# One order for another on GpSimd, ScalarE, VectorE and TensorE in a small vision tower

### Which function is being tuned?

```python
h = patches(x) @ W.T + b; h = concat([cls, h]) + pos_enc      # 64 images x 37 tokens x 256
u = layernorm(h)
xt = layernorm(u) * ln_w + ln_b;  x_prev = shift xt by one token
K, V = (xt*mk + x_prev*(1-mk)) @ Wk.T, (xt*mv + x_prev*(1-mv)) @ Wv.T
R = sigmoid((xt*mr + x_prev*(1-mr)) @ Wr.T)
S_t = S_{t-1} * sigmoid(decay) + K_t                          # scan over tokens
h = h + u + (R * (S*exp(first) + K) * V) @ Wo.T
u2 = layernorm(h)
# blockwise FP4: each block of 16 scaled by max|x|/6, rounded to the FP4 grid, scaled back
gate, up = fp4(u2) @ fp4(w_gate).T, fp4(u2) @ fp4(w_up).T     # inner size 704
h = h + fp4(silu(gate) * up) @ fp4(w_down).T
```

### What was edited?

No operation is added or taken away but idle products of TensorE, and a few operations change engine. GpSimd takes dequant(5), back_by_m(9), dequant(11), round_by_m(14), dequant(13) and back_by_m(15) from VectorE, and VectorE takes round_by_m(3), back_by_m(5), back_by_m(12), back_by_m(14) and dequant(15). TensorE's `keep_busy` calls become 1 at the very beginning and 8 ahead of leave_rest(3, 1), instead of 5 ahead of project(0, 'r') and 2 behind turn_x(0); mix_out(2) moves behind turn_x(0). ScalarE's table load for Silu moves from before weights_rest(1, 0) to before gate(0, 0). The lists of all four engines are also reordered. The order in which the PSUM banks are given out is kept. The diff, cut to its core:

```diff
@@ -387,38 +387,39 @@
       scale_unit(nc.gpsimd, pool, u)
 
   constants()
+  positions()
   dequant(0)
-  positions()
   ln1_small(0)
   round_by_m(1)
   ln1_small(1)
+  dequant(1)
   ln1_small(2)
-  dequant(1)
   back_by_m(2)
   dequant(2)
-  round_by_m(3)
   back_by_m(3)
   dequant(3)
   ln3_small(0)
   back_by_m(4)
   ln3_small(1)
-  back_by_m(5)
+  dequant(5)
   ln3_small(2)
   dequant(7)
+  back_by_m(9)
   dequant(8)
+  dequant(9)
   round_by_m(10)
-  dequant(9)
   back_by_m(11)
+  dequant(11)
   back_by_m(10)
+  round_by_m(12)
   dequant(10)
-  round_by_m(12)
-  back_by_m(12)
+  round_by_m(13)
   dequant(12)
-  round_by_m(13)
-  back_by_m(14)
+  round_by_m(14)
   back_by_m(13)
+  dequant(13)
   round_by_m(15)
-  dequant(15)
+  back_by_m(15)
   dequant(17)
 
         @block.scalar
@@ -596,63 +597,63 @@
   norm(0)
   residual(0)
   affine(0)
-  own_part(0, 0)
-  magnitude(2)
   scale_weights(2)
   norm(1)
   residual(1)
+  own_part(0, 0)
+  magnitude(2)
   own_part(0, 1)
+  receptance(0)
   norm(2)
   residual(2)
-  receptance(0)
+  weights_out(1, 0)
   affine(1)
   affine(2)
+  weights_out(1, 1)
   own_part(1, 0)
   own_part(1, 1)
   magnitude(3)
+  receptance(1)
   magnitude(4)
   weights_rest(0, 0)
+  weights_rest(1, 1)
+  weights_rest(1, 0)
   weights_rest(0, 1)
-  weights_out(1, 0)
-  weights_out(1, 1)
-  receptance(1)
-  silu_table()
-  weights_rest(1, 0)
-  magnitude(5)
-  weights_rest(1, 1)
+  weights_out(2, 0)
   x_norm(0)
   keep_residual(0)
-  weights_out(2, 0)
   weights_out(2, 1)
   weights_out(3, 0)
   magnitude(6)
   weights_rest(2, 0)
   weights_out(3, 1)
+  magnitude(5)
   weights_rest(2, 1)
   weights_rest(3, 1)
   x_out(0)
   x_norm(1)
   x_rest(0)
   weights_rest(3, 0)
+  silu_table()
+  gate(0, 0)
   magnitude(7)
-  gate(0, 0)
   keep_residual(1)
   gate(0, 1)
   down_out(3)
   x_norm(2)
   down_out(1)
+  magnitude(9)
   x_out(1)
   gate(0, 2)
   x_rest(1)
   magnitude(8)
   down_out(2)
-  magnitude(10)
-  magnitude(9)
   gate(1, 0)
   magnitude(11)
+  magnitude(10)
+  down_out(0)
   x_out(2)
   gate(1, 1)
-  down_out(0)
   x_rest(2)
   gate(1, 2)
   magnitude(12)
...
@@ -855,12 +856,12 @@
 
   block_max(0)
   block_scale(0)
+  others()
   block_inverse(0)
   scaled(0)
   magic(0)
   round_by_m(0)
   back_by_m(0)
-  others()
   block_max(1)
   block_scale(1)
   block_inverse(1)
@@ -872,44 +873,45 @@
   magic(1)
   block_max(3)
   block_scale(2)
+  block_scale(3)
   embed_stats(1)
+  embed_mean(1)
   block_inverse(2)
-  embed_mean(1)
   embed_variances(1)
+  back_by_m(1)
   scaled(2)
-  back_by_m(1)
+  block_inverse(3)
+  embed_stats(2)
+  embed_mean(2)
+  block_max(4)
+  embed_variances(2)
+  block_max(5)
   mix(0, 0)
-  embed_stats(2)
   magic(2)
-  embed_mean(2)
-  block_scale(3)
-  embed_variances(2)
+  mix(0, 1)
   round_by_m(2)
-  block_max(4)
-  mix(0, 1)
   block_scale(4)
-  block_max(5)
+  block_scale(5)
+  scan(0)
   block_inverse(4)
-  block_inverse(3)
-  scaled(4)
-  scan(0)
   sum_and_key(0)
   scaled(3)
+  scaled(4)
   times_value(0)
   mix(1, 0)
+  magic(3)
   mix(1, 1)
-  magic(3)
   times_receptance(0)
-  block_scale(5)
+  round_by_m(3)
+  magic(4)
+  scan(1)
   block_inverse(5)
-  scaled(5)
-  scan(1)
   mixing_stats(0)
+  sum_and_key(1)
   mixing_mean(0)
   mixing_variance(0)
-  sum_and_key(1)
   times_value(1)
-  magic(4)
+  scaled(5)
   times_receptance(1)
   round_by_m(4)
   block_max(6)
@@ -917,94 +919,92 @@
   block_inverse(6)
   scaled(6)
   mixing_stats(1)
-  magic(5)
   mixing_mean(1)
   round_fused(6)
+  back_fused(6)
   mixing_variance(1)
-  back_fused(6)
   dequant(6)
+  dequant(4)
+  magic(5)
   round_by_m(5)
-  dequant(4)
   block_max(7)
+  back_by_m(5)
+  block_scale(7)
   mixing_stats(2)
-  block_scale(7)
   block_inverse(7)
   mixing_mean(2)
   scaled(7)
-  dequant(5)
+  hidden(0, 0)
   mixing_variance(2)
+  block_max(9)
+  block_scale(9)
   round_fused(7)
-  hidden(0, 0)
+  block_inverse(9)
   back_fused(7)
-  block_max(9)
+  scaled(9)
   hidden(0, 1)
-  block_scale(9)
+  block_max(8)
   block_max(10)
-  block_max(8)
-  block_scale(10)
-  block_inverse(9)
   block_scale(8)
-  block_inverse(10)
+  magic(9)
   block_inverse(8)
-  scaled(10)
+  round_by_m(9)
   scaled(8)
   hidden(0, 2)
-  scaled(9)
+  block_scale(10)
   block_max(11)
   magic(8)
   block_scale(11)
+  block_inverse(10)
+  block_inverse(11)
   round_by_m(8)
-  block_inverse(11)
+  scaled(11)
...
@@ -1206,36 +1206,36 @@
       last.then_inc(done, 1)
 
   warm()
+  keep_busy(1, "wt", 0, 0)
   embed(0)
   turn_weights(0)
   embed(1)
   turn_z(0)
   embed(2)
   leave_rest(0, 0)
-  leave_rest(0, 1)
-  keep_busy(5, "wt", 1, 0)
   project(0, 'r')
+  turn_weights(1)
+  project(0, 'k')
   turn_z(2)
   turn_z(1)
-  project(0, 'k')
-  turn_weights(1)
+  leave_rest(0, 1)
+  leave_rest(1, 0)
   project(0, 'v')
   project(1, 'r')
   project(1, 'k')
   mix_out(0)
-  leave_rest(1, 0)
+  leave_rest(1, 1)
   project(1, 'v')
-  leave_rest(1, 1)
   turn_weights(2)
   turn_weights(3)
+  leave_rest(2, 0)
   mix_out(1)
-  leave_rest(2, 0)
   leave_rest(2, 1)
-  mix_out(2)
   leave_rest(3, 0)
+  keep_busy(8, "wo", 2)
   leave_rest(3, 1)
   turn_x(0)
-  keep_busy(2, "dt", 1)
+  mix_out(2)
   leave_x_rest(0)
   gate_up(0, 0)
   gate_up(0, 1)
...
```

More of the change, by code:

```diff
@@ L664, in _ @@
             gate(2, 2)
+            h_out(0, 2)
             h_out(0, 1)
-            h_out(0, 2)
+            keep_residual(2)
+            magnitude(15)
             h_out(1, 0)
-            magnitude(15)
             magnitude(16)
             h_out(1, 1)
+            magnitude(17)
             h_out(1, 2)
-            magnitude(17)
             h_out(2, 0)
@@ L675, in _ @@
             h_out(2, 2)
-            keep_residual(2)
         @block.vector
@@ L955, in _ @@
             block_scale(11)
+            block_inverse(10)
+            block_inverse(11)
             round_by_m(8)
-            block_inverse(11)
+            scaled(11)
             back_by_m(8)
-            magic(9)
+            scaled(10)
+            hidden(1, 0)
+            magic(11)
+            block_max(12)
             magic(10)
[L961 to L966, removed]
             round_by_m(11)
             block_scale(12)
+            block_inverse(12)
             hidden(1, 1)
-            block_inverse(12)
+            scaled(12)
             block_max(13)
-            scaled(12)
+            hidden(1, 2)
+            block_max(14)
             block_scale(13)
-            hidden(1, 2)
-            block_inverse(13)
-            block_max(14)
             block_scale(14)
             magic(12)
-            dequant(11)
+            block_inverse(13)
+            block_inverse(14)
             scaled(13)
-            block_inverse(14)
+            scaled(14)
             hidden(2, 0)
-            scaled(14)
+            magic(13)
+            back_by_m(12)
             block_max(15)
@@ L986, in _ @@
             hidden(2, 1)
+            block_inverse(15)
             magic(14)
-            magic(13)
-            round_by_m(14)
             block_max(16)
-            block_inverse(15)
+            scaled(15)
+            hidden(2, 2)
             block_scale(16)
-            hidden(2, 2)
-            scaled(15)
+            block_inverse(16)
+            back_by_m(14)
+            scaled(16)
+            magic(15)
+            dequant(14)
             block_max(17)
[L996 to L999, removed]
             block_scale(17)
-            scaled(16)
-            result(0)
-            back_by_m(15)
             magic(16)
             block_inverse(17)
+            result(0)
             scaled(17)
             round_by_m(16)
+            dequant(15)
             back_by_m(16)
@@ L1245, in _ @@
             turn_x(1)
-            turn_down(2)
             leave_x_rest(1)
             turn_down(0)
+            turn_down(2)
             gate_up(1, 0)
@@ L1257, in _ @@
             gate_up(2, 2)
+            turn_h(0, 2)
             turn_h(0, 1)
-            turn_h(0, 2)
             down(0, 0)
```

### What did one profiled run look like?

One profiled execution on the slowest core, in us unless ns is written; L12 is line 12 of the kernel. 1 busy time (PEld: TensorE's weight loads), 2 busy tenths in 40 slices (PEclk: granted clock), 3 DMA queues, 4 the chain that ended last, 5 costly groups with the idle time before them and its releaser, 6 DMA issues.

```text
span 73.0 us, 1174 instructions; the slowest of 8 cores (71.9 to 73.3 us)
## 1 busy us (share of the span) xinstructions
PE 61.3 (84%) x332; PEld 48.6 (67%) x332; DVE 55.7 (76%) x170; ACT 44.3 (61%) x128; POOL 37.4 (51%) x70
## 2 busy tenths in 40 slices
PE   0991199999999689999979957997999999999920
PEld 0990177688569579998958836775786687575500
DVE  0076842669999997999899969999989999896020
ACT  3303995056689889899896754576657556442300
POOL 5100047024993999649908797830249878432000
PEclk9999999999999999999999999999999999999999
DMA  0999999999600000000000000000000000020201
GB/s 2 266 163 196 298 329 289 367 351 331 241 3 0 0 0 9 13 0 0 0 0 0 0 0 0 9 0 0 0 0 0 0 0 0 0 62 4 62 0 42
DMA packets 2406, 5.55 MB, mean 76 GB/s; under 512 B 440, under 2 KB 1120, under 8 KB 2272
## 3 DMA queue, kind: packets, MB, share of 16 engines
q1 hardware_dynamic: 2256, 5.47, 25.1%
q10 hardware_dynamic: 144, 0.01, 0.1%
HBM read 5.18 MB, written 0.30 MB: 75 GB/s over the span
## 4 chain that ended last, share of the span: by engine, by line
PE 51%; DVE 17%; DMA 10%; ACT 8%; POOL 4%; issue 4%; SPq 1%; DVEq 0%
PE bank L1138 14%; PE bank L1168 11%; DMA patch_t<-in_patches 10%; PE bank L1045 7%; PE bank L1084 4%; POOL ln L335 3%; PE bank L1074 3%; PE bank L1150 3%; DVE gu_nat L714 2%; DVE bank L695 2%; PE bank L1072 2%; PE bank L1076 1%; DVE q_abs L722 1%; ACT own_w L477 1%; ACT q_abs L517 1%
## 5 line engine op out<-in xcount | busy, mean ns | idle before, releaser
L1138 PE MATMUL bank<-gu_t,x_dqt 128*111 128x512 f32 (+3 forms) x54 | 12.6, 380 | 1.3 <-ACT x_dqt L533 1.1
L1045 PE MATMUL bank<-w_t,patch_t 128*111 128x256 f32 (+1 forms) x36 | 11.0, 468 | 3.1 <-DMA patch_t<-in_patches 3.1
L1138 PEld LDWEIGHTS bank<-gu_t,x_dqt 128*111 128x111 f32 (+1 forms) x54 | 8.4, 163 | 4.3 <-ACT x_dqt L533 1.5
L1045 PEld LDWEIGHTS bank<-w_t,patch_t 128*111 128x111 f32 (+1 forms) x36 | 7.3, 209 | 5.7 <-DMA patch_t<-in_patches 3.4
L329 POOL TENSOR_TENSOR gu_nat<-gu_nat,q_scale 128x768 f32<-128x768 f32 (+1 forms) x4 | 5.5, 1384 | 8.0 <-DVE gu_nat L323 7.9
L1168 PE MATMUL bank<-dn_t,h_dqt 128*111 128x256 f32 (+3 forms) x36 | 9.2, 386 | 0.0
L695 DVE TENSOR_REDUCE bank<-gu_nat 128x48 f32<-128x768 f32 (+1 forms) x4 | 3.6, 890 | 6.4 <-DMA gu_nat<-in_w_gate_up 6.4
L1030 PE MATMUL bank<-ident 128*128 128x128 f32 x30 | 5.7, 360 | 2.0 <-POOL cst L344 2.0
L1030 PEld LDWEIGHTS bank<-ident 128*128 128x128 f32 x30 | 5.2, 265 | 2.0 <-POOL cst L344 2.0
L1168 PEld LDWEIGHTS bank<-dn_t,h_dqt 128*111 128x111 f32 (+3 forms) x36 | 5.2, 164 | 2.0 <-issue 1.1
L517 ACT ACTIVATE q_abs<-gu_nat 128x768 bf16<-128x768 f32 (+1 forms) x4 | 3.2, 790 | 5.3 <-DVE gu_nat L714 5.3
(11 more groups left out here) (107 smaller groups left out, 155.7 us busy)
## 6 DMA issues: line engine op xcount, KB each, us to landing
gu_nat<-in_w_gate_up SPq DMA_DIRECT2D x3, 384.0 KB, 8.2
att_t<-in_w_mix SPq DMA_DIRECT2D x1, 1024.0 KB, 10.7
w_t<-in_w_embed SPq DMA_DIRECT2D x2, 384.0 KB, 6.6
dn_nat<-in_w_down SPq DMA_DIRECT2D x1, 704.0 KB, 11.6
patch_t<-in_patches SPq DMA_DIRECT2D x2, 333.0 KB, 7.7
gu_nat<-in_w_gate_up SPq DMA_DIRECT2D x1, 256.0 KB, 8.4
patch_t<-in_patches SPq DMA_DIRECT2D x1, 222.0 KB, 8.4
out<-res SPq DMA_DIRECT2D x2, 96.0 KB
```

Of the source, the lines that this page charges most:

```text
L1045: nc.tensor.matmul(ps[0:n, 0:C], patch_t[:, at:at + n], w_t[:, c, :], start=(c == 0), stop=False)
L1138: last = nc.tensor.matmul(ps[0:n, 0:2 * cn], x_dqt[a][:, j, k, 0:n], gu_t[w][:, k, 2 * c0:2 * (c0 + cn)], start=(k == a == w == 0), stop=( ...
```

### How long did it take before?

| | before |
|---|---|
| time, median of 3 runs | 75.81 us (75.2 to 75.83) |
| the profiled execution's own time | 75.1 us |
| span of its cores, first to last instruction | 71.9 to 73.3 us |
| page shown | core 1, 73.0 us |
| TensorE busy | 61.3 us (84%), 332 instructions |
| VectorE busy | 55.7 us (76%), 170 instructions |
| ScalarE busy | 44.3 us (61%), 128 instructions |
| GpSimd busy | 37.4 us (51%), 70 instructions |
| median granted TensorE clock, die 0 and die 1 | 0.995 and 0.976 of full speed |

### What did the forecast say?

It took VectorE to bound the kernel where the change acts. 75.81 us, +0.25 us for the first transposed x and +0.4 us behind it gave 76.46, say 76.4 us; range 74.9 to 77.2 us.

### Did it help?

Change in run time: +2.5%.

| | before | after |
|---|---|---|
| time, median of 4 runs each | 75.82 us | 77.69 us (77.04 to 78.82) |
| ratio to before, 95% interval | | 1.0246 [1.0163, 1.0329] |
| the profiled execution's own time | 75.1 us | 77.58 us |
| span of its cores | 71.9 to 73.3 us | 73.8 to 75.8 us |
| busy TensorE, VectorE, ScalarE, GpSimd on the page | 61.3, 55.7, 44.3, 37.4 us | 61.6, 56.7, 43.9, 36.9 us |

Of the four runs of each, one of before (79.67 us) and two of after (77.8 and 78.82 us) fell into a slower state of the chip that any kernel can meet; the others, 75.2 to 75.83 us and 77.04 to 77.58 us, lie apart as well. By the interval the slowdown is between 1.6% and 3.3%.

The account below looks back on a forecast made before the run.

Parts of the forecast that it names:

- 0.25 us for the first transposed x: First transposed x: 0.64 us of unit 3's rounding on VectorE, less some 0.4 us by filling gaps, leaves +0.25 us.
- what follows it waits on VectorE's queue, not on TensorE: Behind the first receptance projection: its start about 1.2 us earlier gains nothing, so none of it is counted.
- The first receptance projection 1.2 us earlier: Early stage: with ScalarE's 0.84 us ahead and five idle products gone, it can start about 1.2 us earlier; none counted.
- the rival of 74.6 us: The first projection's 1.2 us carries through and ScalarE follows, about 74.6 us; chance of faster by over 1%: 0.22.
- The extra rounding on VectorE: Unit 3's rounding, on VectorE before the block maximum of the first normed x: 0.64 us on 512 columns.
- the gaps that were to take back 0.4 us: Ahead of the first transposed x: filling gaps takes back some 0.4 us of unit 3's rounding.
- The late part, +0.4 us at the first gate/up product: Third output mixing ahead of x's low part, tile 1's norm later: +0.4 us, passed on by TensorE after 43.45 us.
- the 0.4 us operation that was named: Late stage: tile 1's variance is put behind one more 0.4 us operation, making the norm at 42.59 us later.

Follow-up runs that it names:

- the late part alone: Kernel before up to the last product for group 1's receptance on VectorE and its counterparts, new order with late table load behind; 75.61 us, ratio 1.0046.

### Why was the prediction wrong in its size?

The prediction said 76.4 us: 0.25 us for the first transposed x and 0.4 us for the part behind it, on top of 75.81 us. The changed kernel took 77.69 us.

- **What failed: "what follows it waits on VectorE's queue, not on TensorE", which "leaves +0.25 us for the first transposed x".** It priced VectorE's work and took each operation at the length that it had before. Nothing was allowed for what the new neighbours on VectorE and GpSimd do to each other. Measured, the block maximum of the first normed x came 1.94 us later (counted from tile 0's statistics, the point behind the loads at which the traces are lined up; median of the 8 cores). The kernel before already spoke against the first half: from 26 to 33 us TensorE was busy for 6.78, ScalarE for 6.58 and VectorE for 6.48 of 7 us, and from 23.8 to 34.0 us the chain that ended last ran on TensorE but for about half a microsecond. In the changed kernel VectorE waited 1.38 us for TensorE there.
- **The main cause of the slowdown is one product on GpSimd of two elements per partition, in the first norm of tile 2.** It took 2.10 us in the changed kernel and 0.19 us in the kernel before, because VectorE had begun, 0.13 us ahead of it, a run of six instructions that read SBUF, all but one with two inputs there. The norm of tile 2 came 1.70 us later, and with it its transpose, its affine step and the first value projection, for which VectorE stood idle for 1.38 us; the first product with a value came 1.03 us later. With only two small scales moved so that the run began 0.1 us behind the product, it took 0.19 us and the kernel went from a ratio of 1.0246 to 1.0073 [1.0021, 1.0125]. With the variance of that tile moved back instead, it went to 1.0078 [1.0021, 1.0135].
- **The second cause is the same contention the other way round.** The magic step of unit 4 on VectorE (bf16, one SBUF input, SBUF output) took 1.24 us instead of 0.34 us, beside a GpSimd operation of 1.17 us that had begun 0.13 us ahead of it. With the variance and this step moved back, so with both collisions gone, the kernel took 1.0006 of the time before [0.9963, 1.0049]. The interval overlaps that of the variance alone; the trace separates the two, with the block maximum of the first normed x 0.18 us late instead of 0.54 us.
- The Trainium skill, page "SBUF — State Buffer", section "Who interferes with whom", states that a VectorE instruction with two SBUF inputs contends with a GpSimd instruction that reads SBUF; the same page, section "SBUF: two separate sides", states that of two such contenders the one that starts first has the pair of ports that they share for its whole instruction. That there is such a hold, and in both directions, these traces agree with. In its length they differ: the small product was held through six VectorE instructions, 2.10 us, where the first two together took 0.56 us. Here the measurement decides: what counts is the run of such operations, not the first.
- **The first receptance projection 1.2 us earlier: right, and worth nothing,** as forecast. It came 1.1 us earlier on core 1 by the clock of the trace, and 1.47 us earlier counted from tile 0's statistics (median of the cores). With both collisions gone it was still as early, and the kernel was no faster than before, so the rival of 74.6 us, in which those 1.2 us carry through, did not come about either.
- **The extra rounding on VectorE: about right as a small term.** It took 0.69 us where 0.64 us had been worked out. With both collisions gone the block maximum of the first normed x was 0.18 us late, where +0.25 us had been forecast; the gaps that were to take back 0.4 us were not measured by themselves, so part of the agreement may be luck. Moving that rounding to GpSimd, with the magic step back at its place, made things worse (ratio 1.0282 against 1.0006): two mixes on VectorE took 1.62 instead of 0.71 us beside it.
- **The late part, +0.4 us at the first gate/up product: the size was right, in the changed kernel.** The delay grows from 1.94 to 2.30 us there, and TensorE passes it on to its last product (+2.27 us), as forecast. The variance of tile 1 came 1.43 us after the start of its statistics instead of 1.00 us, which is the 0.4 us operation that was named. GpSimd's power for tile 1's norm took 1.79 us beside VectorE's rescalings, where before the product behind it took 1.61 us beside others. With the late part alone the first gate/up product was 0.70 us late in the trace, but the time rose by 0.46% [-0.02%, +0.95%], which is not clear of zero.
- **Traces and times do not agree in full, and why stays open.** By the traces (median of the cores), TensorE's last product came 2.27 us later in the changed kernel, where the time rose by 1.87 us, and 0.52 us later with both collisions gone, where the time did not rise. One thing acts that way. The time is that of the slowest core, and in the trace of the kernel before core 0 had TensorE's clock at half (1.2 GHz) for 3.4 us at the first gate/up products, behind a stretch in which TensorE was busy for 2.17 of 3.40 us; its last product came 1.4 us later than the median core's. The rows are those of 40.1 to 43.5 and 43.5 to 46.9 us (us, then busy PE, PEld, DVE, ACT, POOL, then the granted clock):

```profile
40.10:43.50 3.40, 2.17 (x15) 1.80 (x15) 2.72 (x6) 2.10 (x9) 3.32 (x3) 1.00 0.02 5
43.50:46.90 3.40, 3.40 (x10) 2.40 (x9) 2.89 (x12) 1.07 (x3) 2.15 (x5) 0.50 0.00 0
```

No core in the trace of any of the changed kernels has that there, and the changed kernel's eight idle calls fill this stretch (TensorE busy for 4.00 of 4.00 us from 40 to 44 us on core 1, 2.77 us before). But it was one core in one trace, the other seven cores of the kernel before kept the full clock with the same gap, and no run changed the idle products alone. So the +0.5 us of the trace may be a real loss that the times hide.
- **The range ended at 77.2 us and the time was 77.69 us.** It had room for the terms that were counted, doubled, and none for a term that was not. The wait that decided it could have been looked for in the kernel before. GpSimd's power of tile 2 took 1.34 us beside a VectorE rounding where it took 0.71 us for tile 0, and a product of one element per partition took 1.61 us, until 0.05 us after two VectorE operations in a row, on the chain that ended last. So small operations on GpSimd already had lengths that depended on their neighbour. The new order put that chain next to a run of two-input operations.

### What carries over to other kernels?

When an order is changed, go through each pair of VectorE and GpSimd operations that will now overlap, and not only through what each engine waits for: an operation's length in the old trace holds only beside its old neighbour. A tiny GpSimd step on the path is at risk whenever VectorE has a run of two-input SBUF operations ahead. Put float32 operations with one input, or ones that read PSUM (TensorE's result memory), where it falls: neither held it here. The margins were thin: the product lost its turn by 0.13 us, and kept it by 0.09 and 0.11 us in two other kernels. Work moved from VectorE to GpSimd can cost more than it frees when it runs beside operations of VectorE that are on the path, as 0.68 us of rounding did here.

### What did the runs show of the hardware?

- A GpSimd product of 74 x 2 elements took 0.19 us by itself or beside VectorE's block maximum, and 2.10 to 2.11 us, on all eight cores, when it began about 0.13 us behind the first of six VectorE instructions in a row. It did not get its turn between two of them, though they are separate instructions.
- A fast bf16 step on VectorE of 0.34 us took 1.24 to 1.28 us when it came about 0.1 us behind a GpSimd operation of 1.16 us; two-input operations of VectorE took 1.62 us (a pair, 0.71 us otherwise) and 1.36 us (0.38 us otherwise) beside GpSimd operations on 512 columns.
- Counted from tile 0's statistics, the same event fell at the same time in different kernels as long as their orders agreed: with the old order in front, the median of every event up to the block maximum of the first normed x lay within 0.01 us of the kernel before. That made traces sharper than times: 1.4 us less at the first gate/up product stood against a time interval of about a half per cent.
